# Sigmoids by tanh, inverse roots on GpSimd, gate products in column groups, and the whole softmax normalisation on VectorE

## The edit

- The two sigmoids of the feed-forward block were an exponential on ScalarE, an addition (on GpSimd or VectorE) and a reciprocal in two halves on VectorE. They become tanh on ScalarE, with `sigmoid(x) = (1 + tanh(x/2)) / 2` folded into the multiplication that follows.
- The inverse roots of layer norm and RMS norm move from ScalarE (logarithm, then exponential) to GpSimd (multiply-add, then a power of -0.5).
- The gates' logarithms and their sums are replaced by gates laid out with tokens along the free axis, four column groups of TensorE, whose products VectorE takes with one reduction.
- VectorE normalises both chunks. GpSimd adds the residual (`y`) and normalises nothing. The relu moves from ScalarE to VectorE.
- The statistics of the next sequence go ahead of `sg`, its normalisation on ScalarE is split around the softmax's exponential, and the feed-forward product comes after the normalisation of tile 1.

```diff
 # TensorE
-                    last = pe.matmul(MI[:, j * H:(j + 1) * H], xT[par][:, 1 + j * P:1 + (j + 1) * P],
-                                     small_wT[:, 3 * D:3 * D + H], start=True, stop=True)
+                    last = pe.matmul(MI[j * GR:(j + 1) * GR, 0:P], small_wT[:, 3 * D:3 * D + GR],
+                                     xT[par][:, 1 + j * P:1 + (j + 1) * P], start=True, stop=True,
+                                     tile_position=(0, j * GR))
...
-                pe.wait_ge(att_a_ready, g + 1)
-                pe.wait_ge(att_b_ready, g + 1)
+                pe.wait_ge(att_ready, g + 1)
 # ScalarE
-                act.activation(r_exp[:, :], MI[:, :], ACT.Exp, scale=-1.0).then_inc(rexp_ready, 1)
+                act.activation(r_tanh[:, :], MI[:, :], ACT.Tanh, scale=0.5).then_inc(rtanh_ready, 1)
...
-            def rms_stage(b, first_job, count):
-                act.wait_ge(proj_read, first_job + 4)
-                act.activation(ln_ms[:, :], ssq[b][:, :], ACT.Ln, bias=eps[:, 1:2], scale=1.0 / DK)\
-                    .then_inc(lnms_done, 1)
-                act.wait_ge(lnms_done, count)
-                act.activation(rms[b][:, :], ln_ms[:, :], ACT.Exp, scale=-0.5).then_inc(rms_ready, 1)
...
 # VectorE
             def gate_stage(s):
...
+                dve.wait_ge(zexp_ready, s + 1)
+                dve.tensor_scalar(z_exp[:, :], z_exp[:, :], 1.0, BIG, ALU.add, ALU.min).then_inc(zone_ready, 1)
+                dve.wait_ge(zone_ready, s + 1)
+                dve.reciprocal(z_exp[:, :], z_exp[:, :]).then_inc(zsig_ready, 1)
+                dve.wait_ge(zsig_ready, s + 1)
+                dve.tensor_reduce(g_prod[:, 0:2], z_exp[:, :].rearrange("p (a t) -> p a t", a=2), AX.X, ALU.mult)\
+                    .then_inc(gprod_ready, 1)
...
-                dve.reciprocal(r_sig[:, t], r_sig[:, t]).then_inc(rsig_done, 1)
+            def k_stage(s):
+                dve.wait_ge(k_filled, s + 1)
+                need(dve, kact_ready, s)
+                dve.tensor_scalar(k_relu[:, :], MI[:, :], 0.0, None, ALU.max).then_inc(krelu_ready, 1)
...
-                dve.tensor_tensor(ffn[:, :], MI[:, :], r_sig[:, :], ALU.mult).then_inc(ffn_ready, 1)
+                dve.scalar_tensor_tensor(ffn[:, :], r_tanh[:, :], 1.0, MI[:, :], ALU.add, ALU.mult).then_inc(ffn_ready, 1)
...
-                dve.reciprocal(f_exp[:, t], f_exp[:, t]).then_inc(fsig_done, 1)
...
-                    if j == 1:
-                        r_stage(s, 1)
-                        v_stage(s)
...
                     dve.tensor_tensor(att[b][0:CH, :, 0:CH], own[b][0:CH, :, :], over(inv_total[b])[0:CH, :, :],
-                                      ALU.mult).then_inc(att_a_ready, 1)
+                                      ALU.mult)
+                    dve.tensor_tensor(att[b][CH:P, :, CH:P], own[b][CH:P, :, :], over(inv_total[b])[CH:P, :, :],
+                                      ALU.mult).then_inc(att_ready, 1)
+                    if j == 0:
+                        k_stage(s)
+                    if j == 1:
+                        v_stage(s)
...
-                    if j == 0:
-                        r_stage(s, 0)
 # GpSimd
+            def rms_stage(b, first_job, count):
+                pool.wait_ge(proj_read, first_job + 4)
+                pool.tensor_scalar(ms_eps[:, :], ssq[b][:, :], 1.0 / DK, RMS_EPS, ALU.mult, ALU.add)\
+                    .then_inc(mseps_done, 1)
+                pool.wait_ge(mseps_done, count)
+                pool.tensor_tensor(rms[b][:, :], ms_eps[:, :], minus_half[:, :], ALU.pow).then_inc(rms_ready, 1)
...
+            def y_stage(s):
+                pool.wait_ge(sg_ready, s + 1)
+                pool.wait_ge(residual_in, (s + 1) * 16)
+                pool.tensor_tensor(y_flat, sg[:, :], y_flat, ALU.add).then_inc(y_ready, 1)
...
-                    pool.wait_ge(inv_ready, g + 1)
-                    pool.tensor_tensor(att[b][CH:P, :, CH:P], own[b][CH:P, :, :],
-                                       inv_total[b][CH:P, :].rearrange("p (h o) -> p h o", o=1)
-                                       .broadcast_to([CH, H, CH]), ALU.mult).then_inc(att_b_ready, 1)
```

More of the change, by code:

```diff
@@ L33 @@
 MASKED = -1.0e30
+BIG = 3.0e38
 LN_EPS = 1.0e-5
@@ L47, in build @@
     NR = 2 * H
+    GR = P // NT
     with ExitStack() as ctx:
@@ L68, in build @@
         ffn_in = sb("ffn_in", [P, 3, D])
-        bg_all = sb("bg_all", [P, H])
+        bg_col = sb("bg_col", [P, 1])
         gain_all = sb("gain_all", [P, 1])
@@ L104, in build @@
         xk = sb("xk", [P, T])
-        r_exp = sb("r_exp", [P, T])
-        r_sig = sb("r_sig", [P, T])
+        r_tanh = sb("r_tanh", [P, T])
         k_relu = sb("k_relu", [P, T])
@@ L109, in build @@
         ffn = sb("ffn", [P, T])
-        f_exp = sb("f_exp", [P, T])
+        f_tanh = sb("f_tanh", [P, T])
         g_act = pair("g_act", [P, T])
[L112 to L115, removed]
+        bg_neg = sb("bg_neg", [P, 1])
+        z_exp = sb("z_exp", [P, P])
+        g_prod = sb("g_prod", [P, 3])
+        g_diag = sb("g_diag", [P, 3, NT, H])
         decay = pair("decay", [P, 2, NT, H])
@@ L122, in build @@
         ssq = pair("ssq", [P, NR])
-        ln_ms = sb("ln_ms", [P, NR])
+        ms_eps = sb("ms_eps", [P, NR])
         rms = pair("rms", [P, NR])
@@ L170, in build @@
         var_ready = sem("var_ready")
-        lnvar_done = sem("lnvar_done")
+        vareps_done = sem("vareps_done")
         rstd_ready = sem("rstd_ready")
@@ L179, in build @@
         z_filled = sem("z_filled")
[L180 to L184, removed]
+        zexp_ready = sem("zexp_ready")
+        zone_ready = sem("zone_ready")
+        zsig_ready = sem("zsig_ready")
+        gprod_ready = sem("gprod_ready")
+        gdiag_ready = sem("gdiag_ready")
         gates_filled = sem("gates_filled")
@@ L189, in build @@
         r_filled = sem("r_filled")
-        rexp_ready = sem("rexp_ready")
+        rtanh_ready = sem("rtanh_ready")
         k_filled = sem("k_filled")
@@ L203, in build @@
         proj_read = sem("proj_read")
-        lnms_done = sem("lnms_done")
+        mseps_done = sem("mseps_done")
         rms_ready = sem("rms_ready")
@@ L305, in _ @@
             sp.dma_start(wk_in, Wk.rearrange("(h e) c -> e h c", h=H)).then_inc(wk_loaded, 16)
-            sp.dma_start(bg_all[:, :], bg.partition_broadcast(P)).then_inc(small_loaded, 16)
+            sp.wait_ge(small_ready, 1)
+            for j in range(NT):
+                sp.dma_start(bg_col[j * GR:j * GR + H, :], bg.rearrange("(p o) -> p o", o=1)).then_inc(small_loaded, 16)
             sp.dma_start(gain_all[:, :], gain.partition_broadcast(P)).then_inc(small_loaded, 16)
@@ L348, in build @@
         PE_MASKS = tuple(j for j in range(NT) if j not in DVE_MASKS)
-        NSMALL = 16 * 4
+        NSMALL = 16 * (3 + NT)
         NFFN = 16 * 4
@@ L620, in setup_hi_stage, with xn_stage @@
                 act.activation(split_dst(n, True), SETUP[n % 4], ACT.Copy).then_inc(setup_hi, 1)
[L622 to L628, removed]
+            def xn_stage(s, par, tiles):
                 act.wait_ge(shift_ready, s + 1)
-                for j in range(NT):
+                for j in tiles:
                     last = act.activation(xn[par][:, j, :], xs[par][:, j, :], ACT.Identity, bias=shift[:, j:j + 1],
                                           scale=rstd[:, j:j + 1])
-                last.then_inc(xn_ready, 1)
+                if NT - 1 in tiles:
+                    last.then_inc(xn_ready, 1)
             def factorsT_stage(b, count):
@@ L661, in mix_stage, with gate_exp_stage @@
                 act.activation(mix_k[:, :], xT[par][:, 0:T], ACT.Copy, scale=one_minus_mu[:, 1:2]).then_inc(mix_ready, 1)
[L663 to L667, removed]
+            def gate_exp_stage(s):
+                act.wait_ge(z_filled, s + 1)
+                if s == 0:
+                    act.wait_ge(small_ready, 2)
+                need(act, gprod_ready, s * 2)
+                act.activation(z_exp[:, :], MI[:, 0:P], ACT.Exp, bias=bg_neg[:, 0:1], scale=-1.0).then_inc(zexp_ready, 1)
             def decay_stage(s, par):
@@ L671, in decay_stage @@
                 n = NT * H
[L672 to L675, removed]
+                act.activation(q_decay[par][:, :, :, 1], MI[:, 0:n].rearrange("p (j h) -> p j h", j=NT), ACT.Copy)
+                act.activation(decay[par][:, 0, :, :].rearrange("p j h -> p (j h)"), MI[:, 2 * n:3 * n], ACT.Copy)
+                act.activation(decay[par][0:CH, 1, :, :].rearrange("p j h -> p (j h)"), MI[0:CH, n:2 * n],
+                               ACT.Copy).then_inc(decay_ready, 1)
             def r_stage(s):
                 act.wait_ge(r_filled, s + 1)
-                need(act, rone_done, s)
-                act.activation(r_exp[:, :], MI[:, :], ACT.Exp, scale=-1.0).then_inc(rexp_ready, 1)
+                need(act, ffn_ready, s)
+                act.activation(r_tanh[:, :], MI[:, :], ACT.Tanh, scale=0.5).then_inc(rtanh_ready, 1)
             def k_stage(s):
```

(113 more changed lines are left out.)

55 lines of the change are left out of this document (21 added, 34 removed).

## What the kernel has to compute

```python
xn = _layernorm(x)
q = _rms_norm(xn @ Wq.T) * qk_gain;  k = _rms_norm(xn @ Wk.T);  v = xn @ Wv.T    # 8 heads of 128
g = sigmoid(xn @ Wg.T + bg)                          # one gate per token and head
attn = softmax(where(mask, q @ k.T / sqrt(DK), -inf))   # inside each chunk of 64
y_in = attn @ v;  kv = k.T @ v
gamma = exp(sum(log(g)))                             # over the 64 tokens of a chunk
# over the chunks: y_cross = q @ state; state = state * gamma + kv
s = (y_in + y_cross) @ Wo.T
# feed-forward: x_prev is xn shifted by one token
r = sigmoid((mu_r * xn + (1 - mu_r) * x_prev) @ W_r)
k = (mu_k * xn + (1 - mu_k) * x_prev) @ W_k
f = r * (square(relu(k)) @ W_v)
out = x + s * (f * sigmoid(f))
```

## The kernel as it stood

| what | value |
|---|---|
| median of 3 runs | 971.7 us (969.73 to 975.48) |
| profiled execution, its own time | 971.35 us |
| its span in the profile | 969.6 us |
| TensorE (PE) busy | 916.9 us, 95% |
| VectorE (DVE) busy | 863.8 us, 89% |
| ScalarE (ACT) busy | 741.1 us, 76% |
| GpSimd (POOL) busy | 602.6 us, 62% |
| granted TensorE clock | 0.996 |
| chain that ended last | PE 55%, DVE 27%, ACT 11% |

### One profiled run, no edit

How to read it: one execution, slowest core, us unless ns; L and a number is a source line. 1 busy time by engine, 2 the same in 40 slices (tenths; PEclk the granted TensorE clock), 3 DMA queues, 4 the chain that set the end, 5 groups by cost and what they waited for, 6 DMA issues and landing times.

```text
span 969.6 us, 17944 instructions
## 1 busy us (share of the span) xinstructions
PE 916.9 (95%) x5820; PEld 777.4 (80%) x5820; DVE 863.8 (89%) x1378; ACT 741.1 (76%) x3105; POOL 602.6 (62%) x511
## 2 busy tenths in 40 slices
PE   6899999999999999999999999999999999999996
PEld 5588787888888788787887888888887887878885
DVE  5798998989989898998989989899898989989896
ACT  5777878788787877778788787887878778787771
POOL 1485666757567485665757567485674856567583
PEclk9999999999999999999999999999999999999998
DMA  4212313213222222313213222122313213122131
GB/s 117 101 54 88 121 45 121 89 45 121 88 78 88 89 77 88 114 53 110 98 46 120 67 98 88 64 102 88 109 56 110 75 69 121 48 107 88 45 110 55
DMA packets 41004, 83.67 MB, mean 86 GB/s; under 512 B 3528, under 2 KB 32592, under 8 KB 32720
## 3 DMA queue, kind: packets, MB, share of 16 engines
q1 hardware_dynamic: 40912, 82.53, 24.1%
HBM read 77.80 MB, written 4.72 MB: 85 GB/s over the span
## 4 chain that ended last, share of the span: by engine, by line
PE 55%; DVE 27%; ACT 11%; issue 4%; POOL 2%; DMA 1%; POOLq 0%; ACTq 0%; DVEq 0%
PE PJ L429 25%; PE OUT L472 9%; PE SC L573 7%; PE OUT L480 6%; DVE r_sig L871 5%; PE SC L460 5%; ACT vp L715 3%; POOL att L1147 2%; ACT xn L631 2%; DVE p_q L968 2%; DVE own L1010 2%; DVE total L1017 2%; DVE woT L920 2%; ACT wqk_in L701 2%; DVE own L998 1%
## 5 line engine op out<-in xcount | busy, mean ns | idle before, releaser
L701 ACT ACTIVATE wqk_in<-PJ 128x128 f32<-128x128 f32 x1008 | 266.1, 293 | 13.4 <-PE PJ L429 11.9
L701 ACT ACTIVATION_READ_ACCUMULATOR wqk_in<-PJ 128x1 f32 x1008 | 225.8, 225 | 0.0
L1147 POOL TENSOR_TENSOR att<-own,inv_total 64x512 f32<-64x512 f32 x64 | 94.9, 1483 | 184.6 <-DVE inv_total L1019 184.6
L429 PE MATMUL PJ<-w_hi,xT_hi 128*128 128x512 f32 x384 | 180.2, 469 | 13.9 <-ACT vp L715 12.9
L429 PE MATMUL PJ<-w_lo,xT_hi 128*128 128x512 f32 x384 | 151.7, 395 | 0.0
L429 PE MATMUL PJ<-w_hi,xT_lo 128*128 128x512 f32 x384 | 151.6, 395 | 0.0
L1114 POOL TENSOR_TENSOR wo_in<-p_q,q_decay 128x512 f32<-128x512 f32 x96 | 123.2, 1301 | 32.7 <-DVE p_q L968 32.7
L1125 POOL TENSOR_TENSOR v_lo<-wv_in,v_hi 128x512 fp32r<-128x512 f32 x96 | 123.5, 1307 | 18.8 <-ACT v_hi L653 18.8
L1104 POOL TENSOR_TENSOR wv_in<-vp,v_scale 128x512 f32<-128x512 f32 x96 | 125.3, 1324 | 11.1 <-ACT vp L715 7.4
L968 DVE TENSOR_TENSOR p_q<-p_raw,factors 128x512 f32<-128x512 f32 x128 | 117.7, 960 | 15.9 <-DMA factors<-factors_hbm 13.0
L472 PEld LDWEIGHTS OUT<-vp,attT 128*128 128x128 f32 x1024 | 125.2, 193 | 6.6 <-DVE sg L1052 1.2
(11 more groups left out here) (155 smaller groups left out, 1934.8 us busy)
## 6 DMA issues: line engine op xcount, KB each, us to landing
factors<-factors_hbm SPq DMA_DIRECT2D x64, 1024.0 KB, 4.6
xs<-in_x SPq DMA_DIRECT2D x16, 256.0 KB, 4.8
y<-in_x SPq DMA_DIRECT2D x16, 256.0 KB, 2.8
out<-y SPq DMA_DIRECT2D x15, 256.0 KB, 2.3
factors_hbm<-factorsT SPq DMA_DIRECT2D x64, 8.0 KB, 1.3
wqk_in<-in_Wq SPq DMA_DIRECT2D x1, 512.0 KB, 4.5
wqk_in<-in_Wk SPq DMA_DIRECT2D x1, 512.0 KB, 4.4
wo_in<-in_Wo SPq DMA_DIRECT2D x1, 512.0 KB, 5.0
```

Of the source, the lines that this page charges most:

```text
L429: last = pe.matmul(pb[:, :], lhsT, rhs, start=(i == 0), stop=(i == len(hi_lo_pairs) - 1))
L701: last = act.activation(dst[:, k * HB + i, 0:D], PJ[k % 2][:, i * D:(i + 1) * D], ACT.Square, accum_out=ssq[b][:, k * HB + i:k * HB + i + 1])
L1147: pool.tensor_tensor(att[b][CH:P, :, CH:P], own[b][CH:P, :, :], inv_total[b][CH:P, :].rearrange("p (h o) -> p h o", o=1) .broadcast_to([CH ...
```

## Forecast, written ahead of the run

TensorE, busy 95% of the span, was taken as the bound: 971.7 us less its 17.1 us softmax wait and a few us gave about 952, less an estimated 8 gave 944 us, 8 times in 10 between 925 and 965 us.

## On the chip

Change in run time: +21.4%.

The kernel with the change took 1180.45 us (median of 4 runs, 1178.81 to 1184.01), the kernel before 972.2 us (969.73 to 975.48). The ratio is 1.2145, with a 95% interval from 1.2098 to 1.2191: slower by 21%. The profiled execution has a span of 1177.0 us and a mean granted TensorE clock of 0.937 (969.6 us and 0.996 before).

The account below looks back on a forecast made before the run.

Parts of the forecast that it names:

- the power's term: GpSimd's RMS power: nothing in the 944 us sum; half a microsecond in each of 64 tiles, 32 us, if late.
- the rival: GpSimd's power late in program order delays factors, `p_q` and scores in 64 tiles: 32 us, about 984 us; slower 0.11.
- the 8 us that the forecast takes off: Estimated half microsecond per sequence for small stalls hidden in TensorE's modelled busy time and ScalarE's lost logarithms and exponentials.
- the turn: Softmax transposes: lose nothing, as both normalisation halves on VectorE take 1.37 us against 1.46 us on GpSimd.
- So the wait goes: TensorE's 17.1 us in 17 waits for GpSimd's softmax half vanish, as the stretch before becomes 3 to 4 us shorter.
- the base of the forecast: With the softmax wait gone, TensorE bounds these tiles; 971.7 less 17.1 and a few us is about 952 us.
- Putting the product of the feed-forward block behind the softmax: Product `ffn` leaves the stretch from `sg` to `att`, helping make that 24.35 us stretch 3 to 4 us shorter.
- TensorE's wait of 15.7 us for ScalarE's eviction of the values: TensorE's other large wait, 15.7 us, comes from two PSUM banks in turn and should stay.
- VectorE's saving: Between `sg` and `att`, VectorE loses two reciprocals, 1.66 and 1.67 us, and the addition `y`, 0.60 us.

## Looking back

### Why the prediction was wrong

The main cause of the loss, with 159 of its 208 us, is the power of -0.5 on GpSimd, which makes the RMS norm's inverse roots. The forecast of 944 us put it at nothing; the prediction said only that no row showed its cost. It takes 3.02 us for the 128x16 mean squares, where ScalarE took 0.52 us for logarithm and exponential, and TensorE, whose next instruction is the transpose of the result, waits 156.2 us for it in 63 tiles. With the power replaced by a multiplication, and all else of the change kept, the kernel took 1021.8 us and not 1180.5; with the power moved to GpSimd and nothing else changed, the kernel before went from 971.6 to 1113.9 us. With the power of half of the columns, and the other half multiplied, the time was 1085.4 us.

Point by point:

- **The step that failed is the power's term: nothing in the sum, and too small in the rival.** As the strongest way to a slower kernel the prediction named a power that comes late, priced it at half a microsecond in each of 64 tiles, 32 us, and gave slower a chance of 0.11 (its 984 us are 952 and 32, without the 8 us that the forecast takes off). That mechanism was the right one; the term measured 2.48 us a tile (156.2 / 63). Half a microsecond was worked out from no row. What the rows of before did allow was a bound on the cover: the last square was read out at 449.4 us and the transpose ran without a wait at 450.25 us, so anything above 0.8 us for the whole RMS stage was going to reach TensorE in that tile, and the old stage, on ScalarE, used 0.52 of it. A new instruction of unknown cost on a path with 0.3 us to spare is no side risk.
- **What the waits do to the clock was not in the sum.** TensorE's matmuls, the same 5820, took 976.5 us instead of 916.9, at a mean granted clock of 0.937 instead of 0.996. After a wait of 4.21 us the clock stood at 0.50. So in this kernel each microsecond waited cost about 1.4 in all: 206 us for 146.8 us of additional waits. It is no fixed price: with the RMS stage moved ahead of the residual on GpSimd and the second tanh behind the squares on ScalarE, TensorE waited 125.5 us for the power at a clock of 0.978, and its matmuls took 931.0 us.
- **That the transposes of the softmax (the turn) lose nothing, "as both halves then take 1.37 us, against 1.46 us on GpSimd", was wrong.** It took VectorE's 0.68 us from a place where GpSimd had stood waiting for the softmax. In the changed kernel the halves took 0.82 and 1.05 us on average, 1.87 us together, and without the power, where GpSimd worked beside them, 2.91 us. The Trainium skill, "SBUF — State Buffer", section "SBUF: two separate sides", says that a VectorE instruction with two inputs from SBUF and a GpSimd instruction that reads SBUF share one pair of ports, which the one that starts first holds for its whole instruction. The trace agrees: beside GpSimd's products each half took 1.44 to 1.47 us instead of 0.68 and ended 0.55 us after the product that had begun before it, and where VectorE began first, its half took 0.68 us.
- **"So the wait goes", of TensorE's 17.1 us for the softmax, came out by luck.** It fell to 4.7 us, because the longer wait for the power stands in front of it. Without the power, and with both of those stages moved, the wait for the softmax was 50.3 us, above the 17.1 us of before, and the kernel took 1000.0 us and not 944. So the base of the forecast, that TensorE alone would set the time of these tiles, did not come true even without the power; that the lengthened normalisation is the reason is read from the trace and not isolated. The 8 us that the forecast took off for hidden stalls and for ScalarE's lighter load came from no row, and no run shows them.
- **Putting the product of the feed-forward block behind the softmax was counted as pure gain.** Its reader, the second tanh on ScalarE, stayed where it was, so ScalarE stood up to 2.3 us before it, and TensorE waited 21.1 us for the squares behind it. With the power out and the RMS stage earlier, moving that tanh alone took the kernel from 1040.8 to 1000.0 us.
- **That TensorE's wait of 15.7 us for ScalarE's eviction of the values should stay was wrong as well**: it fell to 0.8 us, and without the power it was 0.8 us too.
- **VectorE's saving was real and worth nothing.** It is busy for 801.0 us and not 863.8, but TensorE waits for single results of VectorE, the normalised softmax above all, and not for its sum.

In all: 159 of the 208 us go when the power goes. Of the other 50 us, 22 us are two places in the programs' order, measured together with the power out (the RMS stage behind the residual on GpSimd, the second tanh ahead of the squares on ScalarE); moving the first alone made the kernel 19 us slower. The last 27 us stand beside the longer wait for the softmax and were not isolated. The shares depend on what stands beside them, because one wait covers another: with the power kept, mending the two orders gave 93 us (1180.5 to 1087.2), and in that order the power was worth 87 us (1087.2 to 1000.0). In every run that kept it, it was the largest single wait.

### What to carry to other kernels

Before a function is moved to an engine, find its duration there for the shape at hand, or bound what the path leaves free between its last input and its first reader; here that was 0.8 us in one tile, and the instruction took 3 us. An instruction that leaves one engine frees the next engine to start something else, so look at what will then run at the same time and through which memory ports. When a product moves later in one engine's order, move its reader on the other engine too, for an engine in order holds everything behind it.

### What the runs showed of the hardware

- GpSimd's power costs by the column: 1.04 us for 128x4, 1.65 us for 128x8, 3.02 us for 128x16, about 0.165 us a column, while a multiplication of 128x16 takes 0.27 us. The Trainium skill, "GPSIMD Engine Reference", section 3.1, gives an addition about 2.6 cycles per element at 1.2 GHz; the 1.2 to 1.3 us of a 128x512 addition, subtraction or product here are near that (1.1 us, an estimate by that page), but a rule for additions says nothing of the power.
- Equal sums of waits are not equal times. Without the power TensorE's main waits were 69.1 us in all, and 70.7 us with the RMS stage moved ahead of the residual as well. But where waits of 2.15 and 1.32 us now stood close together the granted clock fell to 0.50, and the busy time of the same matmuls rose from 928.3 to 947.0 us. With the wait of 1.32 us taken away and that of 2.15 us left, the busy time was 922.8 us and the mean clock 0.983 instead of 0.956.
- VectorE's 64x512 product with two inputs from SBUF took 0.68 us alone and 1.44 to 1.47 us beside GpSimd's products of 128x512, and ended 0.55 us after the product that had begun before it. Of two such GpSimd products in a row the first took 1.04 us, and the second, behind VectorE's, 1.49 us.
